# Latent attention: where the rounded part of the query is subtracted

### What is the reference?

```python
c_q, c_kv = h_t @ W_DQ + b_DQ, h_t @ W_DKV + b_DKV          # 128 -> 32
q_c = (c_q @ W_UQ + b_UQ)...      # 8 heads x 128
k_c = (c_kv @ W_UK + b_UK)...
v_c = (c_kv @ W_UV + b_UV)...
q_r = (c_q @ W_QR + b_QR)...      # 8 heads x 32
k_r = h_t @ W_KR + b_KR           # 32, the same for every head
scores = concat([q_c, q_r]) @ concat([k_c, k_r]).T / sqrt(160)
attn = softmax(scores, axis=-1)
o = attn @ v_c
return o @ W_O + b_O
```

### What was edited?

The query of a head is written to its bank by a product; ScalarE copies it to q_hi, rounded to fp32r. Before, a second product (take_hi) added minus q_hi on the upper 64 partitions of the bank, and ScalarE copied the bank again, to q_both. Now VectorE makes q_both from the bank in one scalar_tensor_tensor, q_hi x upper_low + bank, where upper_low is -1 on the upper 64 partitions and 0 on the others. It stands behind the first of the head's four maxima, and it frees the bank. The matrix minus_upper, its making in fold_latent and the semaphore q_split go.

```diff
--- before.py
+++ after.py
@@ -1384,7 +1384,6 @@
         self.const = m.sb("l_const", [P, D])
         self.kv_bias = m.sb("l_kv_bias", [P, DC])
         self.q_low, self.upper_low = m.sb("l_q_low", [P, 1]), m.sb("l_upper_low", [P, 1])
-        self.minus_upper = m.sb("l_minus_upper", [P, P], F32R)
 
 
 class LatentRaw:
@@ -1487,7 +1486,6 @@
             def _(eng):
                 eng.wait_ge(in_done, IN)
                 eng.tensor_copy(met[:, :, DC:DKV], qr[:, :, :])
-                eng.tensor_scalar(w.minus_upper[:, :], k.ident[:, :], w.upper_low[:, :], None, ALU.mult)
                 eng.tensor_copy(bias2_hi[:, :, :], bias2[:, :, :]).then_inc(step, 1)
                 eng.wait_ge(copied, 4)
                 eng.tensor_copy(b_uv_wide[:, :, :], b_uv[:, :].unsqueeze(2).to_broadcast([P, H1, P]))
@@ -1531,7 +1529,6 @@
         filled, emptied = [S("a_filled0"), S("a_filled1")], [S("a_emptied0"), S("a_emptied1")]
         pool_ready, h_done = S("a_pool_ready"), S("a_h_done")
         lat_hi_done, key_hi_done, q_hi_done = S("a_lat_hi_done"), S("a_key_hi_done"), S("a_q_hi_done")
-        q_split = S("a_q_split")
         rough, top_done, shift_in = S("a_rough"), S("a_top_done"), S("a_shift_in")
         scores_done, expo_done, pv_done = S("a_scores_done"), S("a_expo_done"), S("a_pv_done")
         added, summed, totals_done, mixed_done = S("a_added"), S("a_summed"), S("a_totals_done"), S("a_mixed_done")
@@ -1625,12 +1622,6 @@
                     eng.matmul(ps_f[n % 2][:, :], w.query[:, h, :, :].rearrange("p c n -> p (c n)"), q_lat[:, :],
                                start=True, stop=True, skip_group_check=True).then_inc(filled[n % 2], 1)
 
-                def take_hi(s, p, h):
-
-                    eng.wait_ge(q_hi_done, s * H1 + h + 1)
-                    eng.matmul(ps_f[(QUERY + h) % 2][:, :], w.minus_upper[:, :], q_hi[:, p, h, :], start=False, stop=True,
-                               skip_group_check=True).then_inc(q_split, 1)
-
                 def rough_scores(s, p, h, t):
                     n = h * T + t
                     if t == 0:
@@ -1692,8 +1683,6 @@
                                 scores(back, 1 - p, h, t)
                             if front is not None:
                                 rough_scores(front, p, h, t)
-                            if front is not None and t == 0:
-                                take_hi(front, p, h)
                             if front is not None and t == 0 and h + 1 < H1:
                                 queries(front, p, h + 1)
                             if back is not None and h in (4, 5) and t == 2:
@@ -1755,11 +1744,6 @@
                     eng.wait_ge(filled[n % 2], nth(n, s))
                     eng.activation(q_hi[:, p, h, :], ps_f[n % 2][:, :], ACT.Copy).then_inc(q_hi_done, 1)
 
-                def query_both(s, p, h):
-                    n = QUERY + h
-                    eng.wait_ge(q_split, s * H1 + h + 1)
-                    eng.activation(q_both[:, p, h, :], ps_f[n % 2][:, :], ACT.Copy).then_inc(emptied[n % 2], 1)
-
                 def read_values(s, quad):
                     eng.wait_ge(pv_done, s * 2 + quad + 1)
                     eng.activation(weighted[:, quad, :], ps_v[:, :], ACT.Copy).then_inc(weighted_done, 1)
@@ -1782,8 +1766,6 @@
                                     read_values(back, 0)
                                 if n == 5 * T + 1:
                                     keep_total(back, 0)
-                            if front is not None and t == 0:
-                                query_both(front, p, h)
                             if front is not None and t == 1 and h + 1 < H1:
                                 query_hi(front, p, h + 1)
                             if nxt is not None and h == 7 and t == 1:
@@ -1818,6 +1800,14 @@
                     eng.tensor_tensor(key_lo[0:DKV, p, :], ps_f[KEY % 2][0:DKV, :], key_hi[0:DKV, p, :].bitcast(F32),
                                       ALU.subtract).then_inc(emptied[KEY % 2], 1)
 
+                def query_both(s, p, h):
+
+
+                    n = QUERY + h
+                    eng.wait_ge(q_hi_done, s * H1 + h + 1)
+                    eng.scalar_tensor_tensor(q_both[:, p, h, :], q_hi[:, p, h, :].bitcast(F32), w.upper_low[:, :], ps_f[n % 2][:, :],
+                                             ALU.mult, ALU.add).then_inc(emptied[n % 2], 1)
+
                 def add_value_bias(s, p):
                     eng.wait_ge(filled[VALUE % 2], nth(VALUE, s))
                     eng.tensor_tensor(value[:, p, :, :], ps_f[VALUE % 2][:, 0:T * DC].rearrange("p (t c) -> p t c", t=T),
@@ -1860,6 +1850,8 @@
                                 n = h * T + t
                                 eng.wait_ge(rough, front * HT + n + 1)
                                 eng.tensor_reduce(top[:, n:n + 1], ps_m[n % 2][:, :], AX.X, ALU.max).then_inc(top_done, 1)
+                                if t == 0:
+                                    query_both(front, p, h)
                             if late is not None and h < 4 and t % 2 == 1:
                                 invert(late, 1, h * 2 + t // 2)
                             if late is not None and (h, t) == (6, 0):
```

### What did one profiled run look like?

One profiled execution on the slowest core, in us unless ns is written; L12 is line 12 of the kernel. 1 busy time (PEld: TensorE's weight loads), 2 busy tenths in 40 slices (PEclk: granted clock), 3 DMA queues, 4 the chain that ended last, 5 costly groups with the idle time before them and its releaser, 6 DMA issues. The chain is left out here.

```text
span 960.6 us, 15327 instructions
## 1 busy us (share of the span) xinstructions
PE 806.2 (84%) x4850; PEld 537.7 (56%) x4850; DVE 616.5 (64%) x1399; ACT 461.8 (48%) x838; POOL 472.3 (49%) x469
## 2 busy tenths in 40 slices
PE   2788888989669988795889999999999999882776
PEld 2355555656458866694446455555565656332665
DVE  4266566776458586483566787787878777433564
ACT  0434444444134377330237575756666666531553
POOL 7333223332124387453008494949485858680343
PEclk9989899999869999896669999999999999996899
DMA  6311111111010000200000000000000000000011
GB/s 228 100 32 34 35 44 44 44 46 44 2 50 2 4 1 1 61 1 1 1 1 1 2 1 2 1 2 0 1 0 1 1 2 1 2 0 26 11 34 44
DMA packets 24660, 21.69 MB, mean 23 GB/s; under 512 B 6338, under 2 KB 19377, under 8 KB 24346
## 3 DMA queue, kind: packets, MB, share of 16 engines
q1 hardware_dynamic: 24218, 20.83, 8.0%
q0 software_dynamic: 384, 0.13, 0.1%
HBM read 10.31 MB, written 2.11 MB: 13 GB/s over the span
## 5 line engine op out<-in xcount | busy, mean ns | idle before, releaser
L1862 DVE TENSOR_REDUCE a_top<-a_ps_m 128x1 f32<-128x512 f32 x256 | 166.9, 666 | 60.5 <-PE a_ps_m L1641 59.9
L1780 ACT ACTIVATE a_expo<-a_ps_s 128x512 f32<-128x512 f32 x256 | 149.5, 603 | 77.0 <-PE a_ps_s L1651 72.7
L1592 POOL TENSOR_TENSOR a_expo_sum<-a_expo_sum,a_expo 128x512 f32<-128x512 f32 x112 | 146.7, 1310 | 17.1 <-ACT a_expo L1780 6.1
L646 DVE TENSOR_TENSOR masked<-ps_e,causal 128x512 f32<-128x512 f32 x128 | 86.1, 684 | 52.1 <-PE ps_e L400 51.8
L1641 PE MATMUL a_ps_m<-a_key_hi,a_q_hi 128*128 128x512 f32 x256 | 109.2, 431 | 11.8 <-DVE a_top L1862 8.8
L1650 PE MATMUL a_ps_s<-a_q_both,a_key_hi 128*128 128x512 f32 x256 | 112.5, 439 | 1.9 <-ACT a_expo L1780 0.6
L1592 POOL TENSOR_TENSOR a_expo_sum<-a_expo 128x512 f32<-128x512 f32 x56 | 72.0, 1286 | 71.7 <-ACT a_expo L1780 71.7
L1651 PE MATMUL a_ps_s<-a_q_hi,a_key_lo 128*128 128x512 f32 x256 | 102.7, 401 | 0.0
L1831 DVE RECIPROCAL a_inverse<-a_total 128x64 f32<-128x64 f32 x128 | 66.5, 532 | 24.5 <-ACT a_total L1769 24.5
L400 PE MATMUL ps_e<-q_heads,k_stack 128*128 128x512 f32 x128 | 62.3, 547 | 23.5 <-DMA q_heads<-q_stack 19.9
L1650 PEld LDWEIGHTS a_ps_s<-a_q_both,a_key_hi 128*128 128x128 f32 x256 | 49.1, 192 | 56.0 <-ACT a_expo L1780 40.0
(11 more groups left out here) (350 smaller groups left out, 1763.2 us busy)
## 6 DMA issues: line engine op xcount, KB each, us to landing
q_heads<-q_stack SPq DMA_DIRECT2D x128, 64.0 KB, 2.0
x<-in_L_attn_x_dram SPq DMA_DIRECT2D x8, 256.0 KB, 2.8
gates<-gate_scratch SPq DMA_DIRECT2D x1, 2048.0 KB, 6.9
out_dram<-x SPq DMA_DIRECT2D x8, 256.0 KB, 2.3
spread_raw<-in_spread_dram SPq DMA_DIRECT2D x1, 1024.0 KB, 6.9
wmod<-in_L_wmod_dram SPq DMA_DIRECT2D x2, 384.0 KB, 3.4
f_wo<-in_L_attn_W_O_dram SPq DMA_DIRECT2D x1, 512.0 KB
z_w<-in_L_ffn_w_dram SPq DMA_DIRECT2D x2, 256.0 KB
```

The lines of the kernel that those rows point to most:

```text
L646: eng.tensor_tensor(masked[:, n % MASKED, :].rearrange("p (j n) -> p j n", j=J0), ps_e[n % 2][:, :].rearrange("p (j n) -> p j n", j=J0), c ...
L1592: eng.tensor_tensor(expo_sum[:, h % RING, :], expo[:, h % RING, 0, :] if t == 1 else expo_sum[:, h % RING, :], expo[:, h % RING, t, :], AL ...
L1780: eng.activation(expo[:, h % RING, t, :], ps_s[n % 2][:, :], ACT.Exp, scale=SCALE).then_inc(expo_done, 1)
L1862: eng.tensor_reduce(top[:, n:n + 1], ps_m[n % 2][:, :], AX.X, ALU.max).then_inc(top_done, 1)
```

### What were the times without the change?

| | |
|---|---|
| median of 3 runs | 966.1 us (962.11 to 966.5) |
| the profiled execution | 962.49 us, its span 960.6 us |
| busy over the span | TensorE 84%, VectorE 64%, ScalarE 48%, GpSimd 49% |
| products `minus_upper` x `q_hi` (L1631) | 64, first start 467.2 us, last start 814.4 us |
| ScalarE copies to `q_both` (L1761) | 64, 38.0 us busy |
| VectorE maxima of rough scores (L1862) | 256, 166.9 us busy |

### What was expected?

VectorE was taken to set the pace: +12 us over six full steps, about -2.5 us without a third sequence, about +1 us without scores, in sum +10 us. Forecast 976 us, 963 to 987 us with 8 chances in 10.

### What happened to the run time?

Run time went up by 1.9%.

The changed kernel takes 980.97 us (median of 4 runs, 979.08 to 985.09), the one before 964.11 us beside it (960.98 to 966.5): slower, ratio 1.0191 with a 95% interval of 1.0156 to 1.0226. The profiled execution's span is 980.1 us against 960.6 us.

A forecast was written before the change was run, and what follows sets the result against it.

The forecast's parts named there:

- VectorE has 0.26 us free in a head of 3.56 us: One head with three sequences in flight: VectorE works 3.30 of 3.56 us; TensorE's fourteen products make about 3.25 us.
- The price: VectorE's new scalar_tensor_tensor per head: put at 0.62 us, from a like operation of 0.75 us less some 0.1 us overlap.
- Heads 0 to 3: Full step: these heads need 3.9 us of VectorE, which sets the pace; +0.35 us a head, +1.4 us.
- Heads 6 and 7: Full step: three and four reciprocals, head 6 the output addition too, leave VectorE next to no slack; +1.2 us.
- Heads 4 and 5: Full step: most idle time before maxima lies here, waiting for TensorE's extra products; they lose 0.3 us each, -0.6 us.
- The sum of these: Full step, all heads together: +2.0 us a step, +12 us in the six full steps.
- The second step: Step without a third sequence: no reciprocals in heads 0 to 3, so it gains about 2.5 us.
- The first step: Step without scores: loses about 1 us.
- The other side: VectorE's idle time absorbs the operations; 64 products leave TensorE, 15 us, giving 951 us; faster by over 0.5%: chance 0.15.

### Why was the prediction right on the outcome, and where its steps missed?

The main cause of the slowdown is VectorE: one more operation of 0.65 us per head on the engine that had almost no gap left (0.26 us in a head of 3.56 us). It is shown on a full step, one in which all three sequences are in flight, by two runs that did one half of the change each: with the VectorE operation added and nothing removed a full step went from 46.62 to 49.90 us, and with the TensorE product removed and nothing added it went to 45.54 us. Both together measured 48.71 us. Moving the operation from behind the first of a head's four maxima to behind the third left the four plain heads (15.08 against 15.09 us) and the end of the step (17.64 against 17.65 us) as they were. A step works through eight heads, and the stage has eight steps with queries. In the profiles the six full ones lost 12.3 us and the two steps before them 4.9 us, where the forecast had +12 and -1.5 us; the medians differ by 16.9 us.

Forecast were 976 us, +10 us, with 963 to 987 us; measured were 981 us. Step by step:

- "VectorE has 0.26 us free in a head of 3.56 us": held. The head took 3.85 us afterwards, with VectorE gapless.
- The price, put at 0.62 us from a like operation of 0.75 us and the overlap of records: it was 0.65 us from start to start, recorded with 0.73 us. The Trainium skill, "Perfetto Trace Analysis", Optimizing Scalar/DVE Operations, says that the access overhead of an instruction shows longer in a profile than it keeps the engine busy, since the write-acknowledgement half overlaps with the next instruction; the trace agrees, with 0.73 and 0.65 us.
- Heads 0 to 3, +1.4 us a step: too large. Heads 1 to 3 lost 0.29 us each, the passage from head 0 to 1 nothing, and the opening of head 0 gained 0.22 us, the product's slot: +0.64 us in all.
- Heads 6 and 7, +1.2 us: from head 7's query product to the end of the step it was +1.57 us. The two operations make 1.30 us of it. Most of the rest is TensorE reaching that query product a slot earlier, 0.28 us ahead of VectorE's maximum against 0.04 us before: with the product removed and nothing added the same stretch grew by 0.24 us too (16.08 to 16.32 us), and the one ahead of it shrank by as much.
- Heads 4 and 5, -0.6 us: it was -0.12 us (+0.11 and -0.23 us), and the 0.23 us is that same slot. VectorE reaches head 4 late, with a sequence's statistics before it, and TensorE waited 1.00 us for a maximum there, where it had been 0.65 us. The idle time that the forecast counted on lay there, but at other moments than the operation.
- The sum of these, +2.0 us a full step: +2.09 us. The misses cancelled, so that this sum came out is luck; that VectorE sets the pace of a full step is not.
- The second step, which has no third sequence, -2.5 us: this step failed, it was +0.91 us. Its heads 1 to 4 did gain 1.7 us, and its opening 0.43 us. But the stretch from head 7's query product on grew from 17.22 to 20.29 us. The forecast left out that its heads 6 and 7 have the same reciprocals as a full step, so the two operations cost their 1.30 us there. On top of that, the normalisation of the next sequence (four operations, 128x128 each) lasted twice as long there. Before:

```profile
531.94 1.53 DVE L772 TENSOR_SCALAR n_xn<-x,n_moments,n_rstd 128x128 f32<-128x128 f32 x4
```

After:

```profile
538.54 3.05 DVE L772 TENSOR_SCALAR n_xn<-x,n_moments,n_rstd 128x128 f32<-128x128 f32 x4
```

These 1.5 us are not VectorE's new operation: the normalisation of this step took 3.00 us with the product removed and nothing added, and 1.53 us with the operation added and the product kept.

- The first step, +1 us: mis-sized, it was +3.95 us. TensorE's granted clock was 0.50 through it, and 0.69 before. With the first step done in the old way and all others in the new the kernel took 976.4 us, 4.5 us less than the changed one, and none of its runs overlapped (976.34 to 978.91 against 979.08 to 985.09 us); the two were not run beside each other, and the intervals of their ratios to the kernel before do overlap (1.0054 to 1.0164 and 1.0156 to 1.0226). But at an equal clock of 0.50 its heads took 3.52 us against 3.50 us: what VectorE's operation costs there, 0.28 us a head against the 3.22 us with neither product nor operation, the missing product gives back. So what costs in this step is the clock. Whether the change holds the clock down or when it rises is chance, is not settled. Of six profiles, one execution each, it rose within this step in the two that make it with the product and without the operation, and stayed at 0.50 through it in the other four: the changed kernel, the product removed, the addition alone, the operation behind the third maximum. The addition alone keeps the product.

The other side, 951 us with VectorE's gaps taking the operations in, didn't come. Even with no VectorE operation at all the removal gave only 958.9 us against 965.6 us, as VectorE then set 3.37 us a head. What the copy that ScalarE lost was worth, no run shows by itself.

### What carries over to other kernels?

Before moving work between engines, add up each engine's work from starts and not from records over one period of the pattern: an engine at 64% of the span can be full in the period that counts. A product of 0.23 us on TensorE, worth 1.1 us of a full step of eight heads when it alone went, is cheap against 0.65 us on the engine that paces the loop, which cost 3.3 us when it alone came. Where buffers of two tiles let no engine run far ahead, idle time elsewhere in the step doesn't pay for it: VectorE's idle time before the maxima fell by 1.6 us in a full step (6.8 to 5.2 us), beside eight new operations of 0.65 us.

### What did the runs show of the hardware that was not expected?

The same VectorE product of two tiles in SBUF took 0.67 to 0.69 us in the changed kernel where GpSimd stood still, and from 0.68 to 1.78 us beside GpSimd's additions, without a change in its text. One of before and one of after, both beside an addition:

```profile
664.18 1.74 DVE L1838 TENSOR_TENSOR a_mixedT<-a_weighted,a_inverse 128x512 f32<-128x512 f32 x1
```

```profile
678.77 0.68 DVE L1828 TENSOR_TENSOR a_mixedT<-a_weighted,a_inverse 128x512 f32<-128x512 f32 x1
```

The short one is not free: the two GpSimd additions around it, one behind the other, lasted 3.20 us, where two of the same kind elsewhere in this profile took 2.66 us.

The new operation, with one tile in the bank and one in SBUF, didn't vary, though about half of the 64 ran beside GpSimd (min, median and max in ns):

```profile
L1808 DVE SCALAR_TENSOR_TENSOR a_q_both<-a_q_hi,l_upper_low,a_ps_f x64: 724/734/740, 473.1 to 837.1; 128x512 fp32r<-128x512 f32 x64
```

The normalisation that went from 1.53 to 3.05 us above reads SBUF alone, too. The Trainium skill, "GPSIMD Engine Reference", Specifications, says that GpSimd's SBUF interfaces are shared with VectorE, with contention for instructions that have two SBUF inputs or run in a two-port mode; the trace agrees on the two-input one, with 0.68 against 1.74 us. Which mode the normalisation ran in, no trace here shows.
